# The way into the last mix of a graph attention kernel: order of the last statistics, the first tile's guess and the threshold loads

## The edit

Five things are changed. ScalarE takes the last block's statistics exponentials ahead of all four exponentials of tile 0 (before: after the first two). VectorE runs 17 of the 33 last statistics steps, then tile 0's guess, with one further statistics step issued after each of the guess's chained instructions (before: all 33 steps, five steps that count the hard rows, a memset, then the guess). The two scattered stores of a tile count on two semaphores, and the transfer queue loads a block's thresholds once the threshold store has landed; the norms are loaded after them, and VectorE waits for the norms at the third mask of a pair's first block, not at its threshold rows. The low part of tile 1's queries is taken after search step 6, not 8. The semaphores `w_ps` and `w_sb` become one.

```diff
-                names += ["slot_full", "slot_read", "h_read", "cut_late"]
+                names += ["h_cut_out", "slot_full", "slot_read", "h_read", "cut_late"]
...
                         else:
                             p = i // 2
-                            sp.wait_ge(g["h_out"], r * (PT * 32) + (p + 1) * 32)
+                            sp.wait_ge(g["h_cut_out"], r * (PT * 16) + (p + 1) * 16)
+                        mix_loads(i, True)
+                        if i % 2 == 0:
+                            sp.wait_ge(g["h_out"], r * (PT * 16) + (p + 1) * 16)
                             tiles_ = slice(p * 2 * TB, (p + 1) * 2 * TB)
                             sp.dma_start(norm[:, tiles_], norm_dram[s].rearrange("(p t) o -> p (t o)", p=P)[:, tiles_]).then_inc(g["norm_in"], 16)
-                        mix_loads(i, True)
...
                             out=cut_dram[s], out_offset=bass.IndirectOffsetOnAxis(ap=gids[:, st, 0:1], axis=0),
-                            in_=hcuts[:, st:st + 1], in_offset=None, bounds_check=N - 1, oob_is_err=False).then_inc(g["h_out"], 16)
+                            in_=hcuts[:, st:st + 1], in_offset=None, bounds_check=N - 1, oob_is_err=False).then_inc(g["h_cut_out"], 16)
...
                 if s > 0:
                     tile_rows_copy(0, 0)
                     tile_q_hi(0, 0)
-                    for n in range(2):
-                        tile_exp(0, 0, n, n % 3, n + 1)
                 stats_prob(NB - 1)
                 if s > 0:
-                    for n in range(2, NU):
+                    for n in range(NU):
                         tile_exp(0, 0, n, n % 3, n + 1)
...
-            def link(ins):
+            def link(ins, beside=None):
 
                 linked[0] += 1
                 ins.then_inc(chain_v, 1)
+                if beside is not None:
+                    beside()
                 dve.wait_ge(chain_v, linked[0])
...
-            def guess(st, sums, top_, mass, ref, number):
+            def guess(st, sums, top_, mass, ref, number, beside=None):
 
                 here = slice(st, st + 1)
-                link(v.tensor_reduce(ttotal[:, here], sums, AX.X, ALU.add))
+                link(v.tensor_reduce(ttotal[:, here], sums, AX.X, ALU.add), beside)
...
-                for n in range(STEPS_REL + STEPS_CUT + STEPS_PLACE):
+                stats_all = STEPS_REL + STEPS_CUT + STEPS_PLACE
+
+                def next_stats():
+
+                    if stepped[0] < stats_all:
+                        stats_step(NB - 1, stepped[0])
+
+                if s > 0:
+                    for n in range(STEPS_REL + 13):
+                        stats_step(NB - 1, n)
+                    st = tile_slot(0)
+                    arrived(g["slot_read"], NU)
+                    guess(st, hsum[:, st, :], htops[:, st:st + 1], hmasses[:, st:st + 1], hrefs[:, st:st + 1],
+                          gids[:, st, 0:1], next_stats)
+                for n in range(stepped[0], stats_all):
                     stats_step(NB - 1, n)
...
                     def cut_rows(r, i):
 
-                        if i % 2 == 0:
-                            dve.wait_ge(g["norm_in"], r * (PAIRS * 16) + (i // 2 + 1) * 16)
                         dve.wait_ge(g["cut_in"], r * (NB * 48) + i * 48 + 48)
...
                             mask(r, i * MU + u)
+                            if u == 2 and i % 2 == 0:
+                                dve.wait_ge(g["norm_in"], r * (PAIRS * 16) + (p + 1) * 16)
...
                     link(v.memset(cutB[DA:DA + 1, :], 0.0))
-                    tile_begin(0, 0, NU)
                     for n in range(12):
                         search_step(0, 0, n)
...
-                        if n == 8:
+                        if n == 6:
                             tile_q_lo(0, 1)
```

More of the change, by code:

```diff
@@ L292, in gnn_kernel @@
         chain_p = sem("chain_p")
-        w_ps, w_sb = sem("w_ps"), sem("w_sb")
+        w_made = sem("w_made")
         chain_v = sem("chain_v")
@@ L623, in gather_tile @@
                     if c >= 2:
-                        pool.wait_ge(g["h_out"], r * (PT * 32) + (c if c == PT + 1 else c - 1) * 32)
+                        stored_tiles = c if c == PT + 1 else c - 1
+                        pool.wait_ge(g["h_cut_out"], r * (PT * 16) + stored_tiles * 16)
+                        pool.wait_ge(g["h_out"], r * (PT * 16) + stored_tiles * 16)
                     tile_list(r, c)
@@ L812, in _ @@
             pe.wait_ge(loaded_first, 16 * LOADS_FIRST)
-            nc.tensor.matmul(psQ[:, 0:DA], w1_sb[:], w2T_sb[:], start=True, stop=True).then_inc(w_ps, 1)
-            pe.wait_ge(w_sb, 1)
+            nc.tensor.matmul(psQ[:, 0:DA], w1_sb[:], w2T_sb[:], start=True, stop=True).then_inc(w_made, 1)
+            pe.wait_ge(w_made, 2)
             pe.wait_ge(ready, 2)
@@ L1220, in _ @@
         def _(act):
-            act.wait_ge(w_ps, 1)
+            act.wait_ge(w_made, 1)
             nc.scalar.copy(wq[:, 0:DA], psQ[:, 0:DA])
-            nc.scalar.copy(wq[:, DA:P], psQ[:, 0:DA]).then_inc(w_sb, 1)
+            nc.scalar.copy(wq[:, DA:P], psQ[:, 0:DA]).then_inc(w_made, 1)
             for s in range(STEPS):
@@ L1533, in _, with share @@
             v = nc.vector
-            def share(out):
-                link(v.scalar_tensor_tensor(out=out, in0=hthird[:], scalar=1 / 3, in1=hthird[:], op0=ALU.add, op1=ALU.mult))
-            def guess(st, sums, top_, mass, ref, number):
+            def share(out, beside=None):
+                link(v.scalar_tensor_tensor(out=out, in0=hthird[:], scalar=1 / 3, in1=hthird[:], op0=ALU.add, op1=ALU.mult), beside)
+            def guess(st, sums, top_, mass, ref, number, beside=None):
                 here = slice(st, st + 1)
-                link(v.tensor_reduce(ttotal[:, here], sums, AX.X, ALU.add))
+                link(v.tensor_reduce(ttotal[:, here], sums, AX.X, ALU.add), beside)
                 v.tensor_scalar(ttarget[:, here], ttotal[:, here], TOP_P, None, ALU.mult)
@@ L1545, in guess @@
                 v.tensor_scalar(tround[:, st, 0:1], ref, 2.0 ** -22, None, ALU.mult)
-                link(v.reciprocal(hin[:], mass))
+                link(v.reciprocal(hin[:], mass), beside)
                 link(v.scalar_tensor_tensor(out=hout[:], in0=ttotal[:, here], scalar=hin[:], in1=tupper[:, here],
-                                            op0=ALU.subtract, op1=ALU.add))
+                                            op0=ALU.subtract, op1=ALU.add), beside)
                 v.tensor_scalar(tround[:, st, 1:2], tround[:, st, 0:1], -1.0, None, ALU.mult)
-                link(v.tensor_scalar(hout[:], hout[:], 1e-20, None, ALU.max))
+                link(v.tensor_scalar(hout[:], hout[:], 1e-20, None, ALU.max), beside)
@@ L1551, in guess @@
                 v.tensor_scalar(haim[:], ttotal[:, here], 1.0 - TOP_P, None, ALU.mult)
                 v.tensor_scalar(tunit[:, here], tupper[:, here], 1.5, None, ALU.mult)
-                link(v.reciprocal(tinv[:, here], hout[:]))
+                link(v.reciprocal(tinv[:, here], hout[:]), beside)
                 v.tensor_tensor(tround[:, st, 0:1], tround[:, st, 0:1], tround[:, st, 1:2], ALU.max)
                 v.tensor_copy(tnumber[:, here], number)
-                link(v.tensor_scalar(tgoal[:, here], haim[:], tinv[:, here], 1.0, ALU.mult, ALU.min))
+                link(v.tensor_scalar(tgoal[:, here], haim[:], tinv[:, here], 1.0, ALU.mult, ALU.min), beside)
@@ L1557, in guess @@
                 v.tensor_scalar(telem[:, here], tupper[:, here], tinv[:, here], None, ALU.mult)
-                link(v.tensor_scalar(hthird[:], tgoal[:, here], 2 / 3, None, ALU.mult))
-                link(v.scalar_tensor_tensor(out=hguess[:], in0=hthird[:], scalar=1 / 3, in1=tgoal[:, here], op0=ALU.add, op1=ALU.mult))
+                link(v.tensor_scalar(hthird[:], tgoal[:, here], 2 / 3, None, ALU.mult), beside)
+                link(v.scalar_tensor_tensor(out=hguess[:], in0=hthird[:], scalar=1 / 3, in1=tgoal[:, here], op0=ALU.add, op1=ALU.mult), beside)
@@ L1560, in guess @@
                 v.tensor_scalar(tround[:, st, 0:1], tround[:, st, 0:1], -1.0, 1.0 - 2.0 ** -20, ALU.mult, ALU.add)
[L1561 to L1565, removed]
+                link(v.tensor_scalar(hguess[:], hguess[:], telem[:, here], AHEAD_OF[s][0], ALU.mult, ALU.mult), beside)
@@ L1567, in narrow @@
+                link(v.tensor_tensor(hguess[:], hguess[:], tgoal[:, here], ALU.add), beside)
+                link(v.tensor_scalar(hthird[:], hguess[:], 1.0, 2 / 3, ALU.min, ALU.mult), beside)
+                share(tnow[:, st, 0:1], beside)
+                link(v.tensor_scalar(ttry[:, here], tnow[:, st, 0:1], tunit[:, here], None, ALU.mult), beside)
             def narrow(st, e):
```

## The computation

```python
def _top_p_attention(X, W1, W2, W3):
    q = X @ W1.T @ W2.T
    k = X @ W3.T
    probs = softmax(q @ k.T)
    idx = argsort(-probs)
    sp = take_along_axis(probs, idx)
    cs = cumsum(sp)
    keep_sorted = cs - sp < 0.9
    mask = zeros(probs.shape, bool).at[rows, idx].set(keep_sorted)
    A = probs * mask
    return A / maximum(A.sum(-1, keepdims=True), 1e-12)

R = adj + eye(N); R = R / R.sum(-1, keepdims=True)
Z, Xf, Xa = 0, x, x
for n in range(2):
    A = _top_p_attention(Xa, W1, W2, W3)
    Xf = R @ Xf
    Xa = A @ Xa
    Z = Z + Xf @ U1[n].T + Xa @ U2[n].T
h = layernorm(x + Z) * ln_g + ln_b
out = layernorm(x + h)
```

## Where the time went without the edit

| what | value |
|---|---|
| time, median of 3 runs | 1663.09 us (1661.16 to 1663.52) |
| the profiled execution's own time | 1664.64 us |
| its span | 1662.8 us |
| PE / DVE / ACT / POOL busy in the span | 92% / 76% / 47% / 15% |
| last ranking logits end; first logits of the sweep start | 1152.7 us; 1231.40 us |
| PE / DVE busy from 1160 to 1220 us | 21.45 us / 48.75 us of 60 |
| granted TensorE clock from 1170 to 1212 us | 0.50 |

### Its profile

How to read it: one execution, slowest core, us unless ns; L and a number is a source line. 1 busy time by engine, 2 the same in 40 slices (tenths; PEclk the granted TensorE clock), 3 DMA queues, 4 the chain that set the end, 5 groups by cost and what they waited for, 6 DMA issues and landing times. The chain is left out here.

```text
span 1662.8 us, 17981 instructions
## 1 busy us (share of the span) xinstructions
PE 1531.0 (92%) x4753; PEld 887.4 (53%) x4753; DVE 1266.9 (76%) x3735; ACT 779.7 (47%) x1237; POOL 244.0 (15%) x283
## 2 busy tenths in 40 slices
PE   7999999979999999998999999998259879899996
PEld 4556556434555555554566666565135445455553
DVE  6788888723677777776799999999868787787664
ACT  4555555412556565564444444444134434445444
POOL 2010210241000000001001111112310221312222
PEclk9999999989999999998999999999569999999998
DMA  7556566644444555555556766672000000000000
GB/s 266 176 154 155 154 171 188 192 180 140 166 173 187 208 208 188 185 202 205 187 155 200 190 182 186 178 177 79 3 2 1 1 8 7 1 7 7 7 7 13
DMA packets 53452, 211.94 MB, mean 127 GB/s; under 512 B 22464, under 2 KB 31232, under 8 KB 32880
## 3 DMA queue, kind: packets, MB, share of 16 engines
q1 hardware_dynamic: 49872, 210.61, 40.7%
q0 software_dynamic: 3488, 0.31, 0.2%
HBM read 206.64 MB, written 4.50 MB: 127 GB/s over the span
## 5 line engine op out<-in xcount | busy, mean ns | idle before, releaser
L1289 ACT ACTIVATE psL<-psL,umax 128x1024 f32<-128x1024 f32 x256 | 278.5, 1088 | 297.1 <-DVE umax L1812 297.0
L1818 DVE MAX8 cand<-psL 128x8 f32<-128x256 f32 (+1 forms) x640 | 372.4, 584 | 57.4 <-PE psL L916 52.1
L915 PE MATMUL psL<-kA,mq 128*128 128x512 f32 x512 | 299.5, 585 | 2.5 <-ACT psL L1289 1.6
L885 PE MATMUL psO<-adj_in,xn 128*128 128x512 f32 x512 | 242.7, 597 | 3.8 <-DMA adj_in<-in_adjT 2.1
L885 PE MATMUL psO<-adj_in,xf 128*128 128x512 f32 x512 | 241.9, 597 | 4.4 <-POOL adj_in L611 4.4
L1097 PE MATMUL psO<-ebuf,xn 128*128 128x512 f32 x512 | 241.5, 593 | 0.5 <-DVE ebuf L2029 0.5
L2029 DVE SCALAR_TENSOR_TENSOR ebuf<-ebuf 128x1024 f32<-128x1024 f32 x128 | 156.7, 1225 | 109.0 <-PE psO L1097 92.2
L1449 ACT ACTIVATE ebuf<-psL 128x1024 f32<-128x1024 f32 x128 | 130.5, 1022 | 187.8 <-PE psL L1143 153.4
L916 PE MATMUL psL<-kB,mq 66*128 66x512 f32 x512 | 203.8, 398 | 0.0
L1398 ACT ACTIVATE ebuf<-psL 128x1024 f32<-128x1024 f32 x128 | 130.9, 1023 | 129.3 <-PE psL L1064 128.9
L1155 PE MATMUL psO<-xf,xa 128*128 128x512 f32 x340 | 167.6, 617 | 5.7 <-DVE xf L2182 5.6
(11 more groups left out here) (341 smaller groups left out, 1962.3 us busy)
## 6 DMA issues: line engine op xcount, KB each, us to landing
adj_in<-in_adjT SPq DMA_DIRECT2D x128, 1024.0 KB, 5.0
adj_in<-in_adj SPq DMA_DIRECT2D x32, 2048.0 KB, 7.6
xaT<-in_xT SPq DMA_DIRECT2D x4, 512.0 KB, 5.4
xa_dram<-xa SPq DMA_DIRECT2D x8, 256.0 KB, 7.8
out<-t SPq DMA_DIRECT2D x8, 256.0 KB, 2.3
list_dram<-ids,place POOLq DMA_INDIRECT x64, 9.3
rel_prob<-cut_dram SPq DMA_DIRECT2D x32, 2.0 KB
cut_dram<-ncut SPq DMA_DIRECT2D x16, 2.0 KB, 8.8
```

The lines of the kernel that those rows point to most:

```text
L885: last = nc.tensor.matmul(psO[:], fs[:, j, :], adj_in[:, r % RING, j % JQ, :], start=(j == 0), stop=(j == JT - 1))
L915: nc.tensor.matmul(o, qA[:, t * P:(t + 1) * P], kA[:, c:c + BI], start=True, stop=False)
L1289: nc.scalar.activation(ps[:], ps[:], ACT.Exp, bias=umax[:, bass.ds(i * UB + k, 1)], scale=1.0, accum_out=usum[:, bass.ds(i * UB + k, 1)]). ...
L1818: last = v.max(cand[:, t % 2, at + c * 8:at + c * 8 + 8], psL[(turn + k) % 3][:, c * WIDE:(c + 1) * WIDE])
```

## Expected

VectorE's chain was taken to set the time from the last ranking block to the sweep's first logits; gains of 2.3, 2.5, 2.0 and 1.4 us sum to 8.2 us, giving 1655 us, range 1650.5 to 1659.5 us.

## On the chip

Run time went down by 0.63%.

The changed kernel takes 1653.51 us (median of 6 runs, 1650.75 to 1656.35) against 1663.3 us before (6 runs, 1661.16 to 1666.56): 9.8 us less, a ratio of 0.9937 with a 95% interval of 0.9921 to 0.9953. The profiled execution took 1653.83 us, its span 1652.0 us.

The account below looks back on a forecast made before the run.

Parts of the forecast that it names:

- The wait for the statistics' exponentials: Between ranking and sweep: VectorE's idle time for the statistics exponentials shrinks from 3.10 to about 0.8 us, gaining 2.3 us.
- The reason given for it: Tile 0's exponentials still end near 1167.3 us because the last two wait for their logits; guess due about 1167.6 us.
- Two chains of small dependent steps, run alternately: On VectorE, the remaining statistics and tile 0's guess, alternated, take about 6.0 us instead of 8.5, gaining 2.5 us.
- Nothing behind the four gains is made longer: After the shortened waits and chains, no later work lengthens; the norms, loaded later, are needed only at the third mask.
- VectorE's wait of 2.08 us for the flag: At tile 0's flag: tile 1's logits, started over 5 us earlier, are done by then, gaining 2.0 us.
- The threshold rows' wait of 1.44 us: At the first threshold rows: loading thresholds first removes the wait behind norm store and norm load, gaining 1.4 us.
- The rival: At the sweep's start: TensorE's granted clock holds about 0.76 for 50 us, losing some 10 us, giving about 1665 us.

## Looking back

### Why the prediction was right, and where its terms were off

The cause of the measured 9.8 us (0.9921 to 0.9953 of the time before) is that VectorE's one chain between the ranking pass and the last mix got 8.46 us shorter, from 70.41 to 61.95 us between the first of the last statistics steps and the mix's first logits. The forecast was 8.2 us of gain and 1655 us; 1653.51 us were measured. Putting back one part of the change at a time made the gap longer each time, by 2.62, 2.84, 1.06 and 1.55 us, so all four parts work, and none hides another. The rest of the 9.8 us, about 1.3 us, is inside what moves from run to run: with the same code ahead of the gap, five kernels reached it within 4 us of one another.

- *The wait for the statistics' exponentials shrinks from 3.1 to about 0.8 us, 2.3 us gained.* It shrank to 0.65 us, 2.46 us gained. With ScalarE's old order alone put back the wait was 3.10 us again. Tile 0's guess, which needs the exponentials that now come later, did not wait for them, as forecast: the last of them ended 0.3 us ahead of it. The reason given for it, that the last two exponentials wait for their logits in any case, was wrong: after the change all four ran back to back, and in the kernel before only the first two had waited.
- *Two chains of small dependent steps, run alternately, take about 6.0 us instead of 8.5, 2.5 us gained.* Under-sized: they took 5.10 us, from the guess's first step at 1166.03 us to the counting step behind the statistics at 1171.13, and the stretch from the statistics' 18th step to the first masked sum of tile 0's search got 3.69 us shorter. A dependent step starts 0.2 us after its predecessor and an independent one about 0.07 us after, so that nearly the whole second chain fits into the waits of the first: the rest of the statistics took 4.99 us with the guess between its steps and 4.46 without. 0.6 us of the 3.69 were no gain of the alternation: one step of the old guess had taken 0.77 us where GpSimd's last list store ended and its addition began, and that collision moved elsewhere. The Trainium skill's page "VectorE: DVE Perf Modes", section "The DRAIN you can't avoid", has eight copies take the same 13.88 us with a semaphore after each as with one after the last, by which the alternation would be worth nothing; the same section adds that a next operation which is not held starts earlier. The trace bears out the second sentence for these steps, most of them of one to four elements a row: with the alternation alone put back the gap was 2.84 us longer.
- *Nothing behind the four gains is made longer.* This step failed, by 0.9 us. The first narrowing round of tile 0's search, the small steps behind its first two masked sums, took 4.32 us instead of 3.24: GpSimd's list stores now fell under VectorE's masked sums, were slowed there, and pushed GpSimd's addition into the narrowing steps, two of which took 0.72 and 0.65 us instead of 0.15 and 0.16. The first masked sum got 0.18 us of it back, as the addition no longer ran beside it. With the alternation alone put back, both were as before (3.24 us for the round), and the gap was 2.84 us longer, not 3.69; in the three kernels with another part put back, which kept the alternation, the round took 4.31 us. The two misses, +1.2 us on the alternation and -0.9 us here, nearly cancel in the sum: that 8.2 us came so close to 8.46 is in part luck.
- *VectorE's wait of 2.08 us for the flag that tells whether tile 0 has unsettled rows goes almost wholly once tile 1's logits start earlier, 2.0 us gained.* The wait fell to 0.34 us, the way to TensorE and back, which the forecast had taken too small: 1.74 us. With the old order alone put back the wait was only 1.38 us and the gap 1.06 us longer. The 0.7 us between 1.38 and 2.08 goes with TensorE's clock: with the old order put back it rose to its upper level at the 13th of tile 1's 16 products, and in the kernel before at the 16th, so that they took 6.23 instead of 6.92 us. The order is therefore worth 1.1 to 1.7 us, by when the clock rises; whether the rest of the change made it rise earlier, or whether this moves from run to run, one trace of each kernel doesn't show.
- *The threshold rows' wait of 1.44 us goes once the thresholds are loaded ahead of the norms, 1.4 us gained.* It went to nothing. With the loads' old order alone put back it was 1.51 us, and the gap 1.55 us longer.
- *The rival: a lower clock at the start of the mix could cost 10 us.* The granted clock of its first 9 us was indeed lower, 0.67 instead of 0.76, and the mix took 430.4 us all the same, against 431.4 before. The low start did not last: over the mix's first 50 us the granted clock was 0.88 after and 0.89 before, and over the whole mix 0.95 in both.

### What to carry to other kernels

Where one engine runs a chain of small dependent steps, its cost is mostly the time from a result to the next start, and a second independent chain can run in it nearly for free; look for two such chains that stand one behind the other. Sum the gains of a serial stretch by the waits in its rows, and then look which engine's work they move under which other's: here moved GpSimd work took back 0.9 of 3.7 us. When runs scatter by several microseconds, judge a part of 1 to 3 us by the same two marks in every trace and put the parts back one at a time.

### What the runs showed of the hardware

GpSimd and VectorE slow each other. The timeline of the kernel after, GpSimd and VectorE; GpSimd's four list stores, its addition, and the two narrowing steps:

```profile
1171.83 0.98 POOL L661 DMA_INDIRECT list_dram<-ids,place  x1 [17.26 <-DVEq L1891]
...
1173.11 2.93 POOL L661 DMA_INDIRECT list_dram<-ids,place  x1 [0.30 <-issue]
1175.24 2.35 DVE L2093 SCALAR_TENSOR_TENSOR xf<-adj_in,ttry 128x2048 f32<-128x2048 f32 x1
1176.35 2.09 POOL L661 DMA_INDIRECT list_dram<-ids,place  x1 [0.30 <-issue]
...
1178.75 0.98 POOL L661 DMA_INDIRECT list_dram<-ids,place  x1 [0.30 <-issue]
...
1179.11 0.72 DVE L1589 TENSOR_TENSOR hspan<-thigh,tlow 128x2 f32<-128x2 f32 x1
1179.74 0.74 POOL L621 TENSOR_TENSOR t<-t,xn 128x256 f32<-128x256 f32 x1
1179.86 0.65 DVE L1590 TENSOR_TENSOR haim<-haim,tgoal 128x1 f32<-128x1 f32 x1
```

And the timeline of the kernel in which the guess alone was put back behind the statistics, with the same two narrowing steps at the end:

```profile
1170.43 0.98 POOL L661 DMA_INDIRECT list_dram<-ids,place  x1 [0.30 <-issue]
1171.71 0.98 POOL L661 DMA_INDIRECT list_dram<-ids,place  x1 [0.31 <-issue]
1172.99 0.98 POOL L661 DMA_INDIRECT list_dram<-ids,place  x1 [0.30 <-issue]
1173.31 0.77 DVE L1541 SCALAR_TENSOR_TENSOR tnow<-hthird 128x1 f32<-128x1 f32 x1
1173.99 0.74 POOL L621 TENSOR_TENSOR t<-t,xn 128x256 f32<-128x256 f32 x1
1174.12 0.21 DVE L1569 TENSOR_SCALAR ttry<-tnow,tunit 128x1 f32<-128x1 f32 x1
...
1180.79 0.15 DVE L1589 TENSOR_TENSOR hspan<-thigh,tlow 128x2 f32<-128x2 f32 x1
1180.98 0.16 DVE L1590 TENSOR_TENSOR haim<-haim,tgoal 128x1 f32<-128x1 f32 x1
```

A list store takes 0.98 us beside VectorE's small steps, and 2.93 and 2.09 us when it meets the masked sums of 2.35 us each. Both slowed stores ended 0.85 us after the end of a masked sum: at 1176.04 and 1178.44 us, where the sums ended at 1175.19 and 1177.59. In the other direction a VectorE step of one or two elements takes 0.65 to 0.77 us where GpSimd's last list store ends and its addition runs. The slowed steps combine two tensor operands; a step with one tensor and a scalar for each row (`ttry`, at 1174.12 us) kept its 0.21 us inside the addition. The Trainium skill's page "SBUF — State Buffer", section "SBUF: two separate sides", calls the pair of ports that VectorE and GpSimd share an exclusive lock: of a VectorE operation with two inputs from SBUF and a GpSimd operation that reads SBUF, the one that starts first has it for the whole instruction. The trace agrees in kind: the masked sum has two such inputs, and 0.98 us turned into 2.93. That the two engines meet on these ports in this kernel was read from the durations and not tried by itself.

TensorE's clock moved a wait by 0.7 us between two kernels that do the same there: after 10.08 and 10.13 us of idle time it began tile 1's 16 products at its lower level (1.2 GHz, granted 0.50, 0.63 us a product) and rose to the upper one at the 16th in one kernel and at the 13th in the other. What made the difference was not found.
